# Fifteen routed blocks of 128 rows in place of all tokens through all experts

## The chip, the cores and the metric

The kernel runs as one program on the 8 cores of one Trainium2 chip, written engine by engine in Bass: each phase of the kernel gives every engine a queue of instructions, and semaphores order them. A batch of the input belongs to a pair of cores: both compute all of its 512 tokens and each stores two of the four tiles of 128 tokens that come out. The metric is the device time of the slowest core, in microseconds. The engines are named as the profile names them: PE (matrix products), PEld (its weight loads), DVE, ACT, POOL, SP (which here only starts transfers).

## The reference, cut to what matters

Four layers follow one another, each added to the stream `x` (4 batches of 512 tokens of 512 numbers) with a gate: a graph attention with a top-k mask, a mixture of experts, a cross attention, and attention with an MLP. The change is in the second:

```python
def _L0_ffn_ref(hidden_states, router_w, w_gate, w_up, w_down, sw_gate, sw_up, sw_down):
    E, TOP_K, H, HS = 8, 2, 256, 512
    logits = x @ router_w
    topk_w, topk_idx = jax.lax.top_k(softmax(logits), TOP_K)
    topk_w = topk_w / jnp.sum(topk_w, axis=-1, keepdims=True)
    g = jnp.einsum('td,edh->teh', x, w_gate)
    u = jnp.einsum('td,edh->teh', x, w_up)
    y = jnp.einsum('teh,ehd->ted', jax.nn.silu(g) * u, w_down)
    combine = jnp.zeros((T, E)).at[jnp.arange(T)[:, None], topk_idx].add(topk_w)
    routed = jnp.einsum('te,ted->td', combine, y)
    shared = (jax.nn.silu(x @ sw_gate) * (x @ sw_up)) @ sw_down
    return routed + shared
```

So each token needs two of the eight experts, and the shared network.

## The kernel before, in words

The phases are functions called in this order: phase_graph (L270), phase_moe (L655), phase_kv (L923), phase_attention (L1123), phase_mlp (L1678). Each engine runs its part of every phase in that order, so a phase begins on an engine when the engine's queue gets there. All orders are written out by hand.

Products are made to fp32 accuracy from fp32r operands: each operand is split into a high part and a rest, and three products are summed (high by high, rest by high, high by rest). A *unit* of weights is 128x3072 numbers, 1536 KB: gate (128x1024), up (128x1024) and down (128x1024), for 256 hidden columns. phase_moe has ten units: the eight experts, and the shared network in two halves. `unit_load` (L186) has SP load a unit into one of two raw buffers. ACT makes the high parts (`gate_up_hi` L202, two activations of 128x1024; `down_hi` L208, one), and the rests are subtracted by POOL (`gate_lo` L218) and DVE (`up_lo` L223, `down_lo` L228), into two buffers `w_hi` and `w_lo`.

The class `Units` (L519) is the loop over units. For each, on all 512 tokens: PE's `gate_up` (L537) makes 48 products of 128x512 for two groups of hidden columns, ACT's `silu` (L586) and DVE's `hidden` (L624) form the hidden layer, ACT's `hidden_hi` (L594) and DVE split it, PE's `down` (L571) makes 24 products, and DVE's `add` (L648) adds the four tiles to `x` times the token's coefficient for that expert: `moe_coefs`, zero where the expert was not chosen. PE's queue has gate_up of unit u+1 ahead of down of unit u. The buffers tie the engines: the high parts of unit u+2 are written once PE has read those of unit u.

At its start phase_moe normalises `x` and turns it (`xT_hi`, `xT_lo`), multiplies by the router weights (L749, L752, between two groups of the first unit), turns the logits (L759), and DVE finds the two best experts and their weights (L783 to L810), beside the first units' products.

Two other pieces lie in this phase. `AttentionWeights.load` (L847) has SP load four matrices of 1024 KB for the later attention, at the phase's start; `query_weights_hi` (ACT, L857, L865) and `query_weights_lo` (POOL, L868, L871) scale and split two of them in four parts, each part of four activations of 128x512 and one subtraction of 128x1024, beside the units 2 to 6. And `add_and_norm` (L240) with `layer_norm_scale` (L260) hands over to phase_kv: after each tile's last add DVE forms mean and variance, POOL the scale and offset (L264, L265), and ACT normalises the tile (L996), with which phase_kv begins.

PSUM is one array `bank` of eight banks of 128x512 numbers.

Of the kernel before, what the change touches and what calls it, by code (L numbers as in the profile page):

```python
# [17 lines left out]
P = 128  # L18
# [37 lines left out]
MOE_UNITS = E_ + 2  # L56
F_ = 2048
MLP_UNITS = F_ // UH
RAWS = 4
# [19 lines left out]
class Count:  # L79


    def __init__(self, sem):
        self.sem, self.value = sem, 0

# [17 lines left out]
def build_program(nc, i, out):  # L102


    with ExitStack() as ctx:
# [10 lines left out]
        def sem(name):  # L116
# [21 lines left out]
            raw_in=[sem(f"unit_raw{p}_arrived") for p in range(RAWS)],  # L138
            gate_h=sem("unit_gate_hi_ready"), gate_l=sem("unit_gate_lo_ready"),
            up_h=sem("unit_up_hi_ready"), up_l=sem("unit_up_lo_ready"),  # L140
            d_h=sem("unit_down_hi_ready"), d_l=sem("unit_down_lo_ready"),
            kv_in=sem("kv_weights_arrived"),
# [4 lines left out]
        g["raw"] += [over(f"unit_raw{p}", [P, UW], F32, "at_raw", (p - 2) * UW) for p in range(2, RAWS)]  # L147
# [29 lines left out]

def raw_of(u):

    if u < MOE_UNITS:  # L180
        return u % 2, u // 2
    v = u - MOE_UNITS
    return v % RAWS, v // RAWS + (MOE_UNITS // 2 if v % RAWS < 2 else 0)


def unit_load(sp, g, u):  # L186

    last = u - 2 if u < MOE_UNITS + 2 else u - RAWS if u >= MOE_UNITS + RAWS else -1
    for done in (g["gate_l"], g["up_l"], g["d_l"]):
        at_least(sp, done, last + 1)  # L190
    src = g["i"]["moe_w"][u] if u < MOE_UNITS else g["i"]["mlp_w"][u - MOE_UNITS]
    r, _ = raw_of(u)
    sp.dma_start(g["raw"][r][:], src).then_inc(g["raw_in"][r], 16)


def raw_ready(act, g, u):
    r, loads = raw_of(u)
    act.wait_ge(g["raw_in"][r], 16 * (loads + 1))
    return g["raw"][r]


def gate_up_hi(act, g, u):  # L202
    raw = raw_ready(act, g, u)
    for part, ready in ((GATE, g["gate_h"]), (UP, g["up_h"])):
        act.activation(g["w_hi"][u % 2][:, part], raw[:, part], ACT.Copy).then_inc(ready, 1)  # L205


def down_hi(act, g, u):  # L208
    act.activation(g["w_hi"][u % 2][:, DOWN], raw_ready(act, g, u)[:, DOWN], ACT.Copy).then_inc(g["d_h"], 1)  # L209


def rest(eng, g, u, part):

    return eng.tensor_tensor(g["w_lo"][u % 2][:, part], g["raw"][raw_of(u)[0]][:, part],  # L214
                             g["w_hi"][u % 2][:, part].bitcast(F32), ALU.subtract)
# [54 lines left out]
def phase_graph(sb, sem, g, att):  # L270
# [6 lines left out]
    def s_(name, shape, dt=F32):  # L277
        at = words[0]
        words[0] += -(-int(np.prod(shape[1:])) // 8) * 8
        return g["over"]("gr_" + name, shape, dt, "at_raw", at)  # L280
# [42 lines left out]
    g["graph_ln"], g["graph_x"], g["kv_ready"] = sem("moe_layer_norm_ready"), x_r, sem("kv_kv_ready")  # L323

    def sync(sp):
# [13 lines left out]
        unit_load(sp, g, 1)  # L339

# [58 lines left out]
    def gpsimd(pool):  # L399
# [7 lines left out]
        pool.memset(half[:], 0.5)  # L407
# [1445 lines left out]
```

## Time and profile before

| | |
|---|---|
| median of three runs | 451.86 us (451.08 to 452.47) |
| span of the profiled execution, slowest core | 449.1 us |
| spans of all cores | 444.6 to 449.1 us |
| PE busy | 361.1 us (80%), 1894 instructions |
| DVE busy | 275.5 us (61%), 627 |
| ACT busy | 212.8 us (47%), 365 |
| POOL busy | 141.2 us (31%), 324 |
| HBM read, written | 37.31 MB, 0.52 MB |

A profile is of one execution, on its slowest core. Its time runs from the span's start; the timed runs include what lies around the span. The clock columns give the granted clock of PE as a share of its full 2.4 GHz: 1.00 is the upper level and 0.50 the lower, 1.2 GHz.

### The profile page before, as it was taken

To read this page: it belongs to the slowest core of one execution; us is meant where nothing else is said; L and a number is where in the kernel's file an instruction comes from. 1 tells how busy PE (TensorE), PEld (TensorE's weight loads), DVE (VectorE), ACT (ScalarE), POOL (GpSimd) and SP (SyncE) were. 2 spreads that over 40 slices of the span, in tenths; PEclk is the share of its full clock that TensorE was granted. 3 is DMA by queue.
4 is the path that set the end of the run, shared out by engine and by line. 5 is a ranking of instruction groups with operands and counts; after the bars stand their busy time and mean duration, and the time that the engine had idled before them with its cause. 6 is when DMAs were issued, how large, how long until landed. Compare 5 with 4: busy or idle time off the path is not lost.

```text
span 449.1 us, 5557 instructions; the slowest of 8 cores (444.6 to 449.1 us)
## 1 busy us (share of the span) xinstructions
PE 361.1 (80%) x1894; PEld 306.6 (68%) x1894; DVE 275.5 (61%) x627; ACT 212.8 (47%) x365; POOL 141.2 (31%) x324
## 2 busy tenths in 40 slices
PE   3500005499999999999999989799759699999997
PEld 1100005378888888888888768589749699999995
DVE  0799994843845534634642868652676965775653
ACT  1388878635345544532312254752054654543520
POOL 1357774522023044050200044383042702432310
PEclk9855555679999999999999996599696978999999
DMA  5900000492332133033033000067950019433001
GB/s 132 326 7 1 1 1 0 104 302 113 142 140 89 54 140 129 12 140 142 0 142 140 0 1 0 2 206 148 212 101 2 1 31 339 193 144 139 1 1 47
DMA packets 10109, 42.95 MB, mean 96 GB/s; under 512 B 3050, under 2 KB 3498, under 8 KB 7082
## 3 DMA queue, kind: packets, MB, share of 16 engines
q1 hardware_dynamic: 9728, 40.27, 28.0%
q0 software_dynamic: 352, 2.33, 1.6%
q8 instruction: 15, 0.25, 0.2%
q14 instruction: 14, 0.11, 0.1%
HBM read 37.31 MB, written 0.52 MB: 84 GB/s over the span
## 4 chain that ended last, share of the span: by engine, by line
PE 67%; POOL 9%; DVE 7%; issue 5%; SPq 4%; DMA 4%; ACT 3%; POOLq 0%; DVEq 0%; ACTq 0%
PE bank L559 36%; PE bank L582 16%; PE bank L1368 3%; PE bank L1462 3%; DMA router_w<-in_router_w 2%; POOL gr_chosen L430 2%; POOL gr_low L431 2%; SPq L1239 2%; POOL gr_mid L433 2%; POOL gr_chosen L429 2%; DVE xT_hi L1219 2%; PE bank L1420 2%; PE bank L1447 1%; PE bank L976 1%; PE bank L880 1%
## 5 line engine op out<-in xcount | busy, mean ns | idle before, releaser
L214 POOL TENSOR_TENSOR unit_lo<-unit_raw,unit_hi 128x1024 fp32r<-128x1024 f32 x18 | 45.0, 2503 | 102.9 <-ACT unit_hi L205 102.9
L631 DVE TENSOR_TENSOR hidden<-bank,silu 128x512 f32<-128x512 f32 x28 | 19.2, 690 | 75.1 <-PE bank L559 42.5
L559 PE MATMUL bank<-xT_hi,unit_hi 128*128 128x512 f32 x160 | 63.7, 398 | 1.4 <-DVE xT_lo L775 1.4
L559 PE MATMUL bank<-xT_lo,unit_hi 128*128 128x512 f32 x160 | 63.4, 396 | 0.0
L559 PE MATMUL bank<-xT_hi,unit_lo 128*128 128x512 f32 x160 | 63.2, 395 | 0.0
L214 DVE TENSOR_TENSOR unit_lo<-unit_raw,unit_hi 128x1024 fp32r<-128x1024 f32 x36 | 49.5, 1410 | 10.9 <-ACT unit_hi L209 10.7
L364 PE MATMUL bank<-ident,gr_sim 128*128 128x128 f32 x32 | 7.4, 424 | 46.9 <-DVE gr_sim L500 46.9
L582 PE MATMUL bank<-unit_hi,h_hi 128*128 128x512 f32 x112 | 43.6, 390 | 0.0
L582 PE MATMUL bank<-unit_lo,h_hi 128*128 128x512 f32 x112 | 43.6, 389 | 0.0
L582 PE MATMUL bank<-unit_hi,h_lo 128*128 128x512 f32 x112 | 43.6, 389 | 0.0
L601 ACT ACTIVATE h_hi<-hidden 128x512 fp32r<-128x512 f32 x28 | 17.6, 630 | 47.6 <-DVE hidden L631 47.6
L205 ACT ACTIVATE unit_hi<-unit_raw 128x1024 fp32r<-128x1024 f32 x36 | 36.0, 1048 | 8.0 <-DMA unit_raw<-in_moe_w 8.0
L592 ACT ACTIVATE silu<-bank 128x512 f32<-128x512 f32 x28 | 16.5, 594 | 48.7 <-PE bank L559 39.5
L364 PEld LDWEIGHTS bank<-ident,gr_sim 128*128 128x128 f32 x32 | 6.9, 329 | 47.5 <-issue 42.6
L392 ACT ACTIVATE gr_junk<-gr_sim,gr_mid 128x512 bf16<-128x512 f32 x48 | 34.7, 723 | 8.8 <-POOL gr_mid L433 8.8
L559 PE MATMUL bank<-ml_xT_hi,unit_hi 128*128 128x256 f32 x128 | 36.9, 289 | 0.0
L559 PE MATMUL bank<-ml_xT_hi,unit_lo 128*128 128x256 f32 x128 | 36.9, 288 | 0.0
L559 PE MATMUL bank<-ml_xT_lo,unit_hi 128*128 128x256 f32 x128 | 36.8, 287 | 0.0
L559 PEld LDWEIGHTS bank<-xT_hi,unit_hi 128*128 128x128 f32 x160 | 30.7, 192 | 8.5 <-DVE xT_lo L775 1.8
L645 DVE SCALAR_TENSOR_TENSOR x<-bank,moe_coefs,x 128x512 f32<-128x512 f32 x40 | 29.1, 748 | 10.8 <-PE bank L582 10.8
L559 PEld LDWEIGHTS bank<-xT_lo,unit_hi 128*128 128x128 f32 x160 | 30.7, 192 | 6.5
L559 PEld LDWEIGHTS bank<-xT_hi,unit_lo 128*128 128x128 f32 x160 | 30.7, 192 | 6.5
(283 smaller groups left out, 848.7 us busy)
## 6 DMA issues: line engine op xcount, KB each, us to landing
unit_raw<-in_moe_w SPq DMA_DIRECT2D x10, 1536.0 KB, 7.5
unit_raw<-in_mlp_w SPq DMA_DIRECT2D x8, 1536.0 KB, 7.6
at_K<-h_hi SPq DMA_DIRECT2D x8, 256.0 KB, 4.5
unit_hi<-in_values POOLq DMA_DIRECT2D x1, 1056.0 KB, 7.2
unit_lo<-in_values POOLq DMA_DIRECT2D x1, 1056.0 KB, 9.8
x<-in_x SPq DMA_DIRECT2D x4, 256.0 KB, 5.5
at_raw<-in_WqT SPq DMA_DIRECT2D x1, 1024.0 KB, 6.6
at_raw<-in_WkT SPq DMA_DIRECT2D x1, 1024.0 KB, 10.7
```

Source lines behind the costliest of these rows:

```text
L205: act.activation(g["w_hi"][u % 2][:, part], raw[:, part], ACT.Copy).then_inc(ready, 1)
L214: return eng.tensor_tensor(g["w_lo"][u % 2][:, part], g["raw"][raw_of(u)[0]][:, part], g["w_hi"][u % 2][:, part].bitcast(F32), ALU.subtract)
L364: last = pe.matmul(bank[:, t, q * P:(q + 1) * P], S[:, q, t * P:(t + 1) * P], ident[:], start=True, stop=True)
L392: act.activation(junk[:, t, :], S[:, t, :], ACT.Sign, bias=mid[:, t:t + 1], scale=-1.0, accum_out=cnt[:, t:t + 1]).then_inc(cnt_s, 1)
L559: last = pe.matmul(to, w[:, at:at + P], a[:, d, :], start=m == 0 and (k == 0 or not more), stop=m == len(passes) - 1 and not more)
L582: last = pe.matmul(g["bank"][:, 4 + at % 4, :], h[:, p, c * n + j * P:c * n + (j + 1) * P], w[:, GU + c * D:GU + (c + 1) * D], start=m == ...
L592: act.activation(g["sil"][:, q % 2, :], g["bank"][:, 2 * (q % 2), :], ACT.Silu).then_inc(self.sil_r, 1)
L601: act.activation(g["h_hi"][:, u % 2, at:at + 512], g["hid"][:, q % 2, :], ACT.Copy).then_inc(self.hhi_r, 1)
L631: dve.tensor_tensor(g["hid"][:, q % 2, :], g["bank"][:, 2 * (q % 2) + 1, :], g["sil"][:, q % 2, :], ALU.mult)\
L645: dve.scalar_tensor_tensor(x[:, t, :], g["bank"][:, 4 + (J * u + j) % 4, :], self.scale(u, t), x[:, t, :], ALU.mult, ALU.add).then_inc(sel ...
L1368: last = pe.matmul(to, w[:, c, o * P:(o + 1) * P], toks, start=n == 0, stop=n == len(passes) - 1)
L1462: last = pe.matmul(to, V(kt)[:, e, :], with_keys(part[e % PROBS], kt), start=e % 2 == 0 and kt == 0 and n == 0, stop=e % 2 == 1 and kt == ...
```

## The change

The layer norm, the router and the shared halves stay on all 512 tokens. The eight experts run on blocks of 128 rows. Each token is entered twice, once for each of its experts: 1024 entries. Expert e has the block e, and what of its entries goes over 128 goes to extra blocks; with 1024 entries there can be seven of these, and always 8+7 = 15 blocks are run, the unused rows being zero. Ranks of the entries within their expert are made by PE with triangular and all-one matrices, and DVE turns them into places and the extra blocks into weight addresses. POOL scatters the normalised tokens' rows to a cleared array in DRAM (eight indirect transfers), SP loads one block's rows at a time (`stage`), and stores its outputs to a second array (`store`), and at the end POOL gathers each token's two outputs (eight indirect transfers), which DVE adds with the token's weights. Units are renumbered: 0 and 16 are the shared halves, 1 to 8 the experts, loaded by SP, and 9 to 15 the extra blocks' weights, gathered by POOL (`load_extra`). During the blocks there are three raw buffers, and still two buffers of split weights (`buffer_of`).

In a block the rows are the stationary operand and gate and up stand side by side in one moving operand of 512 columns, so a block has 12 products of 128x512 for gate and up, and 6 for down, and PE turns the rows (4 small products) and the hidden layer (2). The attention weights are loaded at the kernel's start, after the first units; POOL's new constants stand in phase_graph. The query weights are made after the blocks, on ACT behind the last shared half's hidden layer, on POOL behind the gathers and ahead of `layer_norm_scale`. The MLP's first two loads wait for the last weighted add.

The core of the diff:

```diff
+def buffer_of(u):
+    return u % 2 if u < MLP_FIRST else (u - MLP_FIRST) % 2
...
 class Blocks:
...
+    def place(self, pool):
+        pool.wait_ge(self.cleared, 16)
+        self.routing.places_r.wait(pool, 1)
+        for t in range(T):
+            for k in range(TOP_K):
+                pool.indirect_dma_start(
+                    out=self.rows, out_offset=bass.IndirectOffsetOnAxis(ap=self.routing.at[:, k, t:t + 1], axis=0),
+                    in_=self.kept[t][:], in_offset=None).then_inc(self.placed, 16)
...
+    def gate_up(self, pe, b):
+        g, p = self.g, buffer_of(b + 1)
+        self.x_l.wait(pe, b + 1)
+        pe.wait_ge(g["gate_l"], b + 2)
+        pe.wait_ge(g["up_l"], b + 2)
+        self.hid_r.wait(pe, b - 1)
+        to = g["bank"][:, b % 2, :].rearrange("p (w n) -> p w n", w=2)
+        passes = [(a[b % 2], w[p], d) for d in range(DC) for a, w in
+                  ((self.xT_hi, g["w_hi"]), (self.xT_lo, g["w_hi"]), (self.xT_hi, g["w_lo"]))]
...
+    def split_gate_up(self, act, u):
+        self.gu_p.wait(act, u - 2)
+        gate_up_hi(act, self.g, u)
...
     def sync(sp):
         sp.wait_ge(g["graph_x"], T)
-        att.load(sp, g["i"])
-        for u in range(2, MOE_UNITS):
-            unit_load(sp, g, u)
+        unit_load(sp, g, 2)
+        unit_load(sp, g, 3)
+        unit_load(sp, g, 4)
+        for b in range(STAGED):
+            blocks.stage(sp, b)
+        for b in range(BLOCKS):
+            u = b + 5
+            if u <= LAST_SHARED and not is_extra(u):
+                unit_load(sp, g, u)
+            if b + STAGED < BLOCKS:
+                blocks.stage(sp, b + STAGED)
+            blocks.store(sp, b)
...
     def gpsimd(pool):
...
-        for u in range(MOE_UNITS):
-            gate_lo(pool, g, u)
-            if 3 <= u < 3 + QK_PARTS:
-                att.query_weights_lo(pool, u - 3)
+        gate_lo(pool, g, 0)
+        gate_lo(pool, g, 1)
+        blocks.place(pool)
+        gate_lo(pool, g, 2)
+        for b in range(BLOCKS - 1):
+            u = b + 5
+            if is_extra(u):
+                blocks.load_extra(pool, u)
+            gate_lo(pool, g, b + 3)
+        blocks.bring_back(pool)
+        for part in range(QK_PARTS):
+            att.query_weights_lo(pool, part)
         for t in range(T):
             layer_norm_scale(pool, g, t, ln_v, rstd, nmr, g["moe_ln"], step)
...
     def scalar(act):
...
+        for b in range(BLOCKS):
+            blocks.hidden_hi(act, b)
+            if b + 1 < BLOCKS:
+                blocks.silu(act, b + 1)
+            if b + 2 < BLOCKS:
+                blocks.rows_hi(act, b + 2)
+            if b + 1 < BLOCKS:
+                blocks.split_gate_up(act, b + 3)
+            blocks.out_ready(act, b)
+            if b + 1 < BLOCKS:
+                blocks.split_down(act, b + 3)
+
+        blocks.h_p.wait(act, BLOCKS)
+        units.silu(act, 1)
+        units.hidden_hi(act, 1)
...
+        for part in range(QK_PARTS):
+            att.query_weights_hi(act, part)
...
     def tensor(pe):
...
+        units.gate_up_group(pe, 0, 0, logits_turned)
+        routing.ranks(pe, bank[:, 6, :])
+        units.gate_up_group(pe, 0, 1)
+        routing.places_r.wait(pe, 2)
+        units.down(pe, 0)
+        units.hid_r.wait(pe, units.groups)
+        blocks.turn_rows(pe, 0)
+        blocks.turn_rows(pe, 1)
+        blocks.gate_up(pe, 0)
+        units.acc_r.wait(pe, T)
+        for b in range(BLOCKS):
+            if b + 1 < BLOCKS:
+                blocks.gate_up(pe, b + 1)
+            else:
+                blocks.hid_r.wait(pe, BLOCKS)
+                units.gate_up_group(pe, 1, 2)
+            blocks.turn_hidden(pe, b)
+            if b + 2 < BLOCKS:
+                blocks.turn_rows(pe, b + 2)
+            blocks.down(pe, b)
+        units.gate_up_group(pe, 1, 3)
+        blocks.y_r.wait(pe, BLOCKS)
+        units.down(pe, 1)
...
     def vector(dve):
...
+        routing.choose(dve, step, eids_f, at_f)
+        up_lo(dve, g, 1)
+        routing.find_places(dve, step, bank[:, 6, :])
+        units.product_group(dve, 0)
+        units.hidden_lo_group(dve, 0, 0)
+        down_lo(dve, g, 1)
+        units.product_group(dve, 1)
+        units.hidden_lo_group(dve, 0, 1)
...
+        for b in range(BLOCKS):
+            blocks.hidden_lo(dve, b)
+            if b + 1 < BLOCKS:
+                blocks.product(dve, b + 1)
+            if b + 2 < BLOCKS:
+                blocks.rows_lo(dve, b + 2)
+            if b + 1 < BLOCKS:
+                up_lo(dve, g, b + 3)
+                down_lo(dve, g, b + 3)
```

The functions of a block that are not shown are short. `turn_rows` waits for the staged rows and for rows_lo of block b-2; `rows_hi` (ACT) and `rows_lo` (DVE) split the turned rows, 128x512; `silu` (ACT) and `product` (DVE) form the hidden layer, 128x256, from one bank; `turn_hidden` turns it, `hidden_hi` (ACT) and `hidden_lo` (DVE) split it, 128x256; `down` adds six products into one bank, `out_ready` (ACT) copies it, 128x512, and `split_down` (ACT) is `down_hi` of unit u once down of block u-3 is done. `choose` is three operations of DVE, `find_places` sixteen in a chain, the first eleven to the tokens' places, `weighted` two multiply-adds a tile ahead of the shared half's.

## Rows read from the trace of the kernel before

**Rows 1.** Windows: us, then each engine's busy time (instructions), clock, DMA share, GB/s.

```profile
0.00:89.10 89.10, 23.16 (x67) 14.10 (x67) 66.55 (x272) 59.04 (x128) 47.27 (x244) 0.63 0.24 71
89.10:254.00 164.90, 164.90 (x716) 135.16 (x717) 81.59 (x124) 65.72 (x91) 31.84 (x13) 0.98 0.32 115
```

**Rows 2.** Chain of waits: start, length, engine, tile, line.

```profile
105.34 11.15 PE bank L559 x48
116.49 5.44 PE bank L582 x24
...
258.03 0.56 POOL rstd L264
...
258.89 0.82 ACT silu L996
...
259.75 0.66 PE bank L963 x4
```

**Rows 3.** Groups by line, 85 to 260 us: busy us, mean ns, idle before.

```profile
L559 PE MATMUL bank<-xT_hi,unit_hi 128*128 128x512 f32 x160 | 63.7, 398 | 1.4 <-DVE xT_lo L775 1.4
...
L645 DVE SCALAR_TENSOR_TENSOR x<-bank,moe_coefs,x 128x512 f32<-128x512 f32 x40 | 29.1, 748 | 10.8 <-PE bank L582 10.8
...
L205 ACT ACTIVATE unit_hi<-unit_raw 128x1024 fp32r<-128x1024 f32 x18 | 18.0, 1048 | 8.0 <-DMA unit_raw<-in_moe_w 8.0
...
L871 POOL TENSOR_TENSOR at_w<-at_raw,at_w 128x1024 fp32r<-128x1024 f32 x4 | 9.6, 2391 | 49.5 <-ACT at_raw L865 49.5
L865 ACT ACTIVATE at_raw<-at_raw,at_ln 128x512 f32<-128x512 f32 x8 | 5.3, 711 | 0.0
```

**Rows 4.** All instructions of lines 1523 and 1591: least, median, greatest ns.

```profile
L1523 ACT ACTIVATE silu<-bank x4: 383/383/385, 303.8 to 308.1; 128x256 fp32r<-128x256 f32 x4
...
L1591 DVE TENSOR_TENSOR hidden<-bank,silu x4: 424/425/425, 304.2 to 308.5; 128x256 fp32r<-128x256 f32 x4
```

**Rows 5.** Timeline of DVE, the router: start, length, line, operation.

```profile
107.11 0.18 DVE L783 COPY moe_logits<-bank 128x32 f32<-128x32 f32 x1
107.32 0.19 DVE L784 TENSOR_TENSOR moe_logits<-moe_logits,bank 128x32 f32<-128x32 f32 x1
...
108.81 0.17 DVE L794 CAST moe_at_f<-moe_best_at 128x8 f32<-128x8 uint32 x1
...
114.57 1.23 DVE L214 TENSOR_TENSOR unit_lo<-unit_raw,unit_hi 128x1024 fp32r<-128x1024 f32 x1
```

**Rows 6.** DMA issues: queue, count, KB each, us from issue to landing.

```profile
unit_raw<-in_moe_w SPq DMA_DIRECT2D x10, 1536.0 KB, 7.5
...
out<-x SPq DMA_DIRECT2D x2, 256.0 KB, 2.1
...
at_w<-in_query_rows POOLq DMA_DIRECT2D x1, 32.0 KB, 4.8
```

**Rows 7.** Timelines of DVE and POOL from 384 us; in brackets idle before.

```profile
384.69 4.55 DVE L214 TENSOR_TENSOR unit_lo<-unit_raw,unit_hi 128x1024 fp32r<-128x1024 f32 x2
...
385.08 3.08 POOL L214 TENSOR_TENSOR unit_lo<-unit_raw,unit_hi 128x1024 fp32r<-128x1024 f32 x1 [9.62 <-ACT unit_hi L205]
```

**Rows 8.** Windows of PE: us, PE busy (instructions), clock, DMA share, GB/s.

```profile
326.20:328.30 2.10, 0.07 (x2) 1.00 0.54 115
328.30:332.00 3.70, 3.61 (x26) 1.00 0.43 96
356.40:358.80 2.40, 0.01 (x1) 0.83 0.00 0
358.80:364.80 6.00, 6.00 (x32) 0.50 0.00 0
...
375.20:378.40 3.20, 3.20 (x17) 0.50 1.02 311
```

**Rows 9.** Line 1277, POOL's issue of a direct transfer: ns.

```profile
L1277 POOL DMA_DIRECT2D unit_lo<-in_values x1: 557/557/557, 293.4 to 293.4; - x1
```

**Rows 10.** Timeline of POOL: the idle stretch before 13.53.

```profile
13.53 1.05 POOL L411 TENSOR_TENSOR rstd<-var_eps,minus_half 128x4 f32<-128x4 f32 x1 [11.22 <-DVE var_eps L449]
```

More of the change, by code:

```diff
@@ L83, in __init__, with wait, mark, after @@
         self.sem, self.value = sem, 0
+class Signal:
+    def __init__(self, sem, before=0):
+        self.sem, self.before = sem, before
+    def wait(self, eng, value):
+        if value > 0:
+            eng.wait_ge(self.sem, self.before + value)
+    def mark(self, ins, by=1):
+        ins.then_inc(self.sem, by)
+    def after(self, value):
+        return Signal(self.sem, self.before + value)
 def linked(eng, count):
@@ L339, in sync @@
         unit_load(sp, g, 1)
+        g["blocks"].clear(sp)
+        att.load(sp, i)
     def tensor(pe):
@@ L407, in gpsimd @@
         pool.memset(half[:], 0.5)
+        pool.memset(g["blocks"].kept[0][:], 0.0).then_inc(g["zero_ready"], 1)
         step(pool.memset(g["minus_half"][:], -0.5))
+        g["constants"](pool, step)
         pool.wait_ge(lnst, 1)
@@ L519, with __init__ @@
 class Units:
-    def __init__(self, sem, tag, g, first, units, tiles, xT, scale, mod=None):
+    def __init__(self, sem, tag, g, items, tiles, xT, scale, mod=None, before=None):
         self.xT_hi, self.xT_lo = xT
-        self.g, self.first, self.units, self.tiles, self.scale, self.mod = g, first, units, tiles, scale, mod
+        self.g, self.items, self.units, self.tiles, self.scale, self.mod = g, items, len(items), tiles, scale, mod
         self.tokens = len(tiles) * P
@@ new lines, in __init__ @@
+        per_group, per_tile = (before.units * before.groups, before.units * len(before.tiles)) if before else (0, 0)
+        self.g_ps = before.g_ps.after(per_group) if before else Signal(sem(tag + "_gate_done"))
+        self.u_ps = before.u_ps.after(per_group) if before else Signal(sem(tag + "_up_done"))
+        self.sil_r = before.sil_r.after(per_group) if before else Signal(sem(tag + "_silu_ready"))
+        self.hid_r = before.hid_r.after(per_group) if before else Signal(sem(tag + "_hidden_ready"))
@@ L755, in tensor @@
[L755 to L768 removed]
+        pe.wait_ge(xt_l, T)
@@ L778, in vector @@
         down_lo(dve, g, 0)
-        up_lo(dve, g, 1)
-        units.hidden(dve, 0)
         both = bank[:, 5, 0:T * 2 * E_].rearrange("p (t k e) -> p t k e", k=2, e=E_)
```

585 lines of the change are left out of this document (417 added, 168 removed).

## The prediction

> **What bounds the kernel now.** I read the span cut into stretches first. From 89.10 to 254.00 us, the mixture of experts, PE is busy 164.90 of 164.90 us at a granted clock of 0.98 while DVE works 82, ACT 66 and POOL 32 us [rows 1]: this stage is bound by matmuls alone. The chain of waits says the same: a unit is 48 matmuls in 11.15 us and 24 in 5.44 [rows 2], 0.227 to 0.232 us each; the 0.40 that the groups by line give for one 128x512 product [rows 3] overlaps its neighbours, so I price products by the chain. Ten units of 16.3 us fill the stage. The stage ends where POOL's scale for the second tile lets ACT normalise it for the next stage, at 258.89 [rows 2]. The profiled execution is known by its span, 449.1 us; the median of the timed runs, 451.86, lies 2.8 above it, and I add that to every span below.
>
> **What is removed, and what a block needs.** 720 matmuls go. The two halves of the shared network keep 2x72; each of 15 blocks has 12+6 of the same width and 6 small products that turn rows and hidden layer. At 0.227 us a block is 18x0.227 = 4.1 us of PE, plus 6 turns at 0.17 (four of them in 0.66 [rows 2]), 1.0, and 0.5 that I put for filling the pipeline after its three waits (bounds 0 and 1.2, one product's 0.40 of length each): 5.6. The others need, per block: ACT three splits of 128x1024 at 1.05 [rows 3], two 256-wide operations at 0.38 [rows 4] and two 512-wide ones near 0.6: 5.1 us; DVE two splits at 1.23 [rows 5] and the small ones: 4.3; POOL one split, 2.4; DMA 2.1 MB, 1536 KB of it landing in 7.5 us and 256 KB in 2.1 [rows 6]. Were these free to overlap, 15 blocks would cost 84 us where eight units cost 130.
>
> **Why I don't take 5.6.** They are not free: only two buffers hold split weights. The products of block b+2 need unit b+3 split, its splits overwrite those of block b, and ACT's queue puts them behind hidden_hi(b), silu(b+1) and rows_hi(b+2), which wait for PE's products of b+1. In the units of before there were 16 us of matmuls to hide that chain; here are 5. From the end of turn_hidden(b), called T(b): ACT's hidden_hi 0.4, silu 0.4, rows_hi 0.6 (it starts at 0.7, behind PE's turn of those rows) bring it to 1.2 after pipelined starts; gate_hi ends at 2.2 and up_hi at 3.2 (two at 1.05 [rows 3]); POOL's gate_lo takes 2.4 from 2.35 to 4.75. DVE's up_lo could start at 3.2. Rows show what happens beside POOL's split: DVE's pair, 2x1.23 alone, took 4.55 us from 384.69, and ended 1.1 us after POOL's own split, which ran 385.08 to 388.16 and took 3.08 instead of 2.39 [rows 3, 7]. So the later one of two waits out the other: up_lo runs 4.75 to 5.95. PE starts at 6.0, 12x0.227 = 2.72, then turn_hidden(b+1) with its wait 0.5: the period P is 9.2 us (8.1 if up_lo is not held, 9.9 if both are stretched).
> The Trainium skill, "SBUF — State Buffer", section "Who interferes with whom", says that a DVE operation with two inputs in SBUF and a GpSimd operation exclude each other, the second to issue waiting for the first. The pair above agrees with it; the sum would be 9.2 by the rule, and 9.9 by a port shared in equal parts.
>
> **The clock.** In such a period PE rests 3.7 us (down(b) ends at 2.3, the next products start at 6.0). Rows show rests that kept the full clock (2.10 us, and 1.00 granted after it) and one of 2.40 in which it fell to 0.50 [rows 8]. I take it as lost in four blocks of five. Two such spells under load lasted 3.20 and 6.00 us at 0.50 [rows 8], and each costs half its length; a block's own products at that level last 5.1 us, so a loss costs 1.6 to 2.6, and I take 1.75, near the shorter. 0.8x1.75 = 1.4: P = 10.6 us, against a loss-free 9.2 and an always-low 12.1.
>
> **The start.** PE gets its input at 89.1, as before. The logits now come first: eight matmuls at the lower level, 12 gate matmuls and a turn: 96.9. DVE's chain from logits to the indices takes 1.9 us (107.11 to 108.98 [rows 5]); 98.8; choose adds 0.5, up_lo(1) 1.2 with PE's rank matmuls beside it, 100.5; then find_places, 11 dependent operations at 0.21 [rows 5] with 0.7 for the wider ones, and 5 more: places at 103.5, weights' places at 104.7. Only then DVE takes up the hidden layer of unit 0, in turns with ACT (product 0.7, split 0.6, rest 0.7, down_lo(1) 1.2, and again): 5.9 us, down(0) at 110.6. PE has been idle since 105.9, so its 24 matmuls take 8 rather than 5.4: 118.6. An add (0.75 [rows 3]), up_lo(2), down_lo(2) and rows_lo stand on DVE before the first block: 122.6. 24 matmuls, 5.4, a lost clock, 2.2 in both, and the turn: T(0) = 131 (129 with the clock).
> POOL's eight scatters run meanwhile. No indirect transfer stands in the trace; the nearest rows are POOL's plain issues at 0.56 us [rows 9], and I bound one by 0.56 and by POOL's whole split, 2.4, and take 1.1, twice the plain one, since it reads 128 addresses. 103.5+8.8 = 112.3, a landing of 2.1 to 4.8 [rows 6] and a staging of 2.1: about 119, covered by down(0). At 2.4 each the first block waits 9.6 us more.
>
> **What costs nothing.** POOL's constants (13 operations, about 4 us) stand where POOL was idle for 11.22 us before 13.53 [rows 10]; uncovered they would cost 4. Clearing 3.9 MB and loading 4.2 MB of attention weights go where DMA is 24% busy [rows 1], and nothing needs either before 81; uncovered, 6 to 15 us. Staging, storing and unit loads need 9 to 12 us of a queue's landing time a block but overlap on 16 engines, with three buffers; the gathered weights for blocks 8 to 14 are issued five units ahead, and two periods, 21 us, cover 7.5. The MLP's first loads start some 30 us later against the rest, and the stages between them and their use hide 7.6.
>
> **The tail.** T(13) = 131+13x10.6 = 268.8. The last period has a group of the shared half in place of a block: its gate weights' rests at 4.8, 24 matmuls 5.4, clock 1.8, turn 0.5, 12.5 in all: T(14) = 281.3. From there: down(14) 2.4, its copy 3.1, its store landed 5.3, eight gathers at 1.1: POOL free at 14.1. ACT ends the shared half's hidden layer at 9.4 and only then makes the query weights, 16 operations of which eight keep it busy for 5.3 us [rows 3]: 10.6, 20.0. POOL subtracts their four parts at 2.39 [rows 3], from 14.1 on: 23.7, and 24.7 with one collision as above. Before the change these eight splits lay beside matmuls that ran on; now layer_norm_scale, which waits behind them in POOL's queue, is what the next stage waits for. Two tiles at 0.75 (0.86 from one's start to its use [rows 2]): T(14)+26.2 = 307.5, against 258.9. PE has been idle some 10 us by then and starts at the lower level, 2.5 us (half of 5, within the spells of [rows 8]). Sum: 48.6+2.5 = +51; the span is 500 and the time 503 us.
>
> **The rivals.**
> A, the clock survives (P = 9.2, T(0) = 129, last step 10.8): T(14) = 259.4, the scale at 285.6, +26.7+2.5: 481 us. For it: a rest of 2.1 us did so. Against it: the rest here is 3.7.
> B, the other side: the splits keep pace with PE because ACT reaches them earlier than I count, and a block costs its PE work, 5.6. T(14) = 129+13x5.6+10.8 = 212.6, the scale 238.8: 434 us. It decides at P below 7.0. For it: no engine's own work exceeds 5.6. Against it: gate_hi, up_hi and their rests alone are 4.8 us in a row, plus 2.7 of products and 1.2 of ACT's queue, with POOL's split the longest and one-to-one behind ACT's.
> C, indirect transfers are dear (2.4 each on POOL): 9.6 at the start and 8x1.3 = 10.4 in the tail, 523 us.
> E, PE never regains the full clock among the blocks (P = 12.1: 2.6 for the products, 0.3 for the turns more than 9.2): 13x1.5 and 1.5 at the end, 524 us.
> The Trainium skill, "TensorE: Matmul & The Clock Gate", section "HAM oscillation — how this bites in real kernels", says that short bursts parted by waits can each run at half the clock; by that rule, E, 524 us. The trace bears it out in part: 375.20 to 378.40 is such a burst, yet 326.20 to 328.30 is a rest without loss [rows 8].
> That blocks don't come to run in place of the units is hardly possible: the number of blocks is fixed, 15 for any routing, and so is the work.
>
> **How the numbers follow.** Forecast 0.44, its own range 490 to 515 (P from 9.7 to 11.5); A 0.18; C 0.12; E 0.12; other slower ways 0.03; B 0.08; an outcome between B and A within 0.3% 0.03. 0.3%, about 1.4 us, is what a measurement of this kernel can tell from no change. Faster is B, 0.08; the same 0.03; slower the rest, 0.89. The range 472 to 530 holds the forecast, A down to a period of 8.5, C and E up to 12.6; it leaves out B and the ends, 0.15 in all.
>
> **What would show it.** Right: in the stage, PE busy near half, gaps of 3 to 4 us ended by DVE's rest of the up weights, that rest behind POOL's; block starts 10 to 11 us apart, the granted clock mixed; the end of the stage waiting on POOL behind query weights. Wrong: gaps ended by staging or by gathered weights (DMA is the bound), ends of gaps with up_lo at 1.2 us right behind up_hi, block periods under 8, or scatters over 2 us each.

## The result, and the profile after

The changed kernel takes 510.94 us (median of 4 runs, 508.40 to 513.36) against 452.17 before (451.08 to 454.14): a ratio of 1.129, with a 95% interval of 1.125 to 1.134. The forecast was 503 us, with 490 to 515 as the likeliest case's own range. The profile is of core 3, whose span is 506.7 us; the eight spans lie between 499.2 and 506.7. Where one die held a lower clock than the other in some runs of a version, the time given below is that of its other runs.

First the windows of the changed kernel, cut where on the median core the first block's hidden layer is turned, where the last but one is, and where the next stage begins; on core 3, whose rows these are, that comes 3 to 6 us later (us; busy time and instructions of PE, PEld, DVE, ACT, POOL; granted clock; DMA share; GB/s):

```profile
89.00:134.00 45.00, 33.22 (x118) 23.66 (x118) 22.00 (x59) 16.77 (x21) 16.01 (x12) 0.73 0.56 201
134.00:275.00 141.00, 91.33 (x320) 67.77 (x319) 67.05 (x66) 58.57 (x92) 37.36 (x20) 0.83 0.49 168
275.00:314.00 39.00, 25.87 (x97) 19.46 (x95) 20.96 (x15) 18.61 (x30) 19.50 (x13) 0.85 0.23 68
```

Where PE was busy for all of its stage [rows 1], it is now busy for 91 of the blocks' 141 us, at 0.83 of its clock, and no other engine is busy for half of it: a chain, not an engine, sets the length. The chain of waits shows one period of it (start, length, what):

```profile
191.45 0.18 ACT silu L955
191.74 0.45 issue
192.19 2.02 ACT unit_hi L262 x2
194.24 2.55 DVE unit_lo L271
196.79 0.28 issue
197.07 4.58 PE bank L948 x12
201.65 0.23 PE bank L969 x2
202.02 0.17 issue
202.19 0.18 ACT silu L955
```

From one silu to the next are 10.74 us: two splits, DVE's rest of the up weights, which takes 2.55 instead of 1.23 [rows 5], and 12 products, which take 4.58 instead of 12x0.227 = 2.72. The groups by line of the same stretch say that it is so in every block (134 to 275 us; busy us and mean ns; idle before them and what ended it):

```profile
L948 PE MATMUL bank<-unit_hi,bl_xT_hi 128*128 128x512 f32 x55 | 31.3, 569 | 43.5 <-DVE unit_lo L271 43.5
...
L271 DVE TENSOR_TENSOR unit_lo<-unit_raw,unit_hi 128x1024 fp32r<-128x1024 f32 x26 | 47.8, 1876 | 15.6 <-ACT unit_hi L262 15.6
L271 POOL TENSOR_TENSOR unit_lo<-unit_raw,unit_hi 128x1024 fp32r<-128x1024 f32 x13 | 30.6, 2356 | 92.4 <-ACT unit_hi L262 92.4
```

PE's idle time ahead of its products, 43.5 us over 13 blocks, ended on DVE's rests every time. POOL's own rest takes 2.36 us on average, no more than the 2.39 of a subtraction of that shape before [rows 3]: DVE alone is lengthened, so the two do not share a port in equal parts, the other case that the prediction named. For the runs together, and against the prediction, the landmarks of a run are best taken as the median of its eight cores, since the slowest core is another one in each run. T(b) is here the start of ACT's split of block b's hidden layer, the period is (T(13)-T(0))/13, the tail goes from T(14) to the normalising of the second tile, and the rest from there to the end of the span:

```
                                     input   T(0)  period  T(13)  T(14)   tail   rest  span
predicted (slowest core's terms)      89.1  131.0   10.6   268.8  281.3   26.2  192.7   500
before                                89.5     -      -       -      -      -   187.8  446.3
changed kernel                        89.7  133.6   10.84  274.3  284.4   29.1  188.4  503.1
splits one block earlier              89.8  134.2    7.54  232.0  240.7   28.9  189.2  458.2
POOL takes down's rest, DVE gate's    89.4  134.2    8.97  253.0  262.0   29.8  188.7  480.4
PE busy in its rests                  90.0  133.1    9.18  252.4  263.8   28.8  188.7  484.5
scales ahead of subtractions          90.1  132.9   10.85  273.9  284.0   21.4  195.7  504.4
large loads later                     90.0  133.1   10.85  274.7  284.8   29.0  188.3  503.2
early splits, five raw buffers        90.8  134.5    6.91  224.8  233.0   31.7  187.9  454.9
the same, subtractions spread         89.9  132.1    7.19  226.4  234.6   24.3  191.8  451.7
changed kernel, subtractions spread   90.4  133.4   10.83  274.4  284.5   21.4  190.4  497.2
shared halves first                   89.9  140.3    6.70  227.6  230.7   19.1  190.1  439.1
the same, half the weights loaded     89.7  140.2    6.42  223.2  226.4   19.3  190.8  436.3
shared halves first, stores freed     90.4  141.0    6.71  228.2  231.3   18.7  189.9  439.7
the same, DVE freed                   89.6  140.2    6.93  230.2  233.4   19.7  192.9  446.9
```

### The profile page after: what moved, and what is told of

Same layout as the page of the kernel before. It is cut to its first block, busy times and chain, and to the rows that moved or that the text cites. A ratio compares the mean times of both kernels' runs of the same rounds, so it can differ in the third digit from the quotient of the medians.

```text
span 506.7 us, 5340 instructions; the slowest of 8 cores (499.2 to 506.7 us)
## 1 busy us (share of the span) xinstructions
PE 341.9 (67%) x1686; PEld 280.0 (55%) x1686; DVE 300.3 (59%) x643; ACT 238.5 (47%) x414; POOL 183.3 (36%) x366
## 4 chain that ended last, share of the span: by engine, by line
PE 46%; DVE 16%; POOL 9%; ACT 9%; issue 8%; SPq 6%; DMA 5%; DVEq 0%; ACTq 0%; POOLq 0%
PE bank L948 14%; PE bank L624 12%; DVE unit_lo L271 7%; ACT unit_hi L262 5%; PE bank L654 4%; SPq L1683 4%; DVE x L1254 3%; DMA router_w<-in_router_w 3%; PE bank L1812 3%; PE bank L1906 2%; POOL gr_chosen L497 2%; POOL gr_low L498 2%; POOL gr_mid L500 2%; POOL gr_chosen L496 2%; PE bank L1891 2%
## 5 line engine op out<-in xcount | busy, mean ns | idle before, releaser
L271 DVE TENSOR_TENSOR unit_lo<-unit_raw,unit_hi 128x1024 fp32r<-128x1024 f32 x50 | 81.9, 1671 | 21.8 <-ACT unit_hi L262 17.0
L948 PE MATMUL bank<-unit_hi,bl_xT_hi 128*128 128x512 f32 x60 | 34.6, 577 | 44.1 <-DVE unit_lo L271 43.5
L262 ACT ACTIVATE unit_hi<-unit_raw 128x1024 fp32r<-128x1024 f32 x50 | 50.1, 1058 | 0.0
L948 PEld LDWEIGHTS bank<-unit_hi,bl_xT_hi 128*128 128x128 f32 x60 | 16.8, 280 | 53.4 <-issue 48.7
L948 PE MATMUL bank<-unit_hi,bl_xT_lo 128*128 128x512 f32 x60 | 32.7, 546 | 0.0
L948 PE MATMUL bank<-unit_lo,bl_xT_hi 128*128 128x512 f32 x60 | 32.5, 542 | 0.0
L266 ACT ACTIVATE unit_hi<-unit_raw 128x1024 fp32r<-128x1024 f32 x25 | 26.5, 1061 | 7.1 <-PE bank L654 7.1
L624 PEld LDWEIGHTS bank<-ml_xT_lo,unit_hi 128*128 128x128 f32 x128 | 24.9, 195 | 0.2
L654 PE MATMUL bank<-unit_hi,h_hi 128*128 128x512 f32 x48 | 20.7, 432 | 6.3 <-issue 6.3
L624 PEld LDWEIGHTS bank<-ml_xT_hi,unit_hi 128*128 128x128 f32 x128 | 24.7, 193 | 0.2
L624 PEld LDWEIGHTS bank<-ml_xT_hi,unit_lo 128*128 128x128 f32 x128 | 24.8, 194 | 0.0
## 6 DMA issues: line engine op xcount, KB each, us to landing
rows_by_expert<-bl_kept SPq DMA_DIRECT2D x1, 3840.0 KB, 28.9
```

The lines of the kernel that those rows point to most:

```text
L262: act.activation(g["w_hi"][buffer_of(u)][:, part], raw[:, part], ACT.Copy).then_inc(ready, 1)
L266: act.activation(g["w_hi"][buffer_of(u)][:, DOWN], raw_ready(act, g, u)[:, DOWN], ACT.Copy).then_inc(g["d_h"], 1)
L271: return eng.tensor_tensor(g["w_lo"][buffer_of(u)][:, part], g["raw"][raw_of(u)][:, part], g["w_hi"][buffer_of(u)][:, part].bitcast(F32), ...
L624: last = pe.matmul(to, w[:, at:at + P], a[:, d, :], start=m == 0 and (k == 0 or not more), stop=m == len(passes) - 1 and not more)
L654: last = pe.matmul(g["bank"][:, 4 + at % 4, :], a[:, h, c * n + j * P:c * n + (j + 1) * P], w[:, GU + c * D:GU + (c + 1) * D], start=m == ...
L948: last = pe.matmul(to, a[:, d, :], both, start=m == 0, stop=m == len(passes) - 1)
```

## The experiments

**The splits one block earlier.** When the products of block b+1 are done, the buffer of unit b+4 is free, but the changed kernel's queues split unit b+3 there:

```diff
-            if b + 1 < BLOCKS:
-                blocks.split_gate_up(act, b + 3)
+            if b + 4 <= LAST_SHARED:
+                blocks.split_gate_up(act, b + 4)
```

and the same for POOL's gate_lo and DVE's up_lo.

> The gate and up weights of a block are split one block earlier: each iteration of ACT, POOL and DVE handles unit b+4 where the changed kernel handles b+3 (its buffer is free then, since the products of block b+1 are done). Theory: the block period of 10.8 us is a chain, products of one block, then the splits and rests of the next unit, then the next products; an earlier split takes it off the path, the period falls to 6 to 7.5 us (PE's own 5.6, transfers 2.05 MB at 326 GB/s 6.3), and the time falls by 13 x 4 = 52 to about 459 us (450 to 470). Rival: the blocks are bound by how much the engines and transfers must do (a unit lands in 7.4 us, staged rows in 4.5): the period stays over 9.5 us and the time over 495.

Measured: 464.16 us, ratio to before 1.026 (1.020 to 1.031), and a period of 7.54: the time lies in the theory's range, the period just above it. So 3.3 us of the 10.84 were the queue order, by which a block's splits started only after the products ahead of them, and not the work. What came in its place, in the chain of waits of that kernel (core 0):

```profile
173.31 8.62 DMA unit_raw<-in_moe_w,ro_weights_at
...
188.62 8.71 DMA unit_raw<-in_moe_w,ro_weights_at
...
204.04 9.39 DMA unit_raw<-in_moe_w,ro_weights_at
```

A gathered unit is asked for when one of three buffers comes free, and lands 8.6 to 9.4 us later; in this stretch one such wait stands in two blocks.

**Who subtracts which rest.** In the blocks DVE took gate_lo and up_lo, POOL down_lo.

> In the blocks DVE subtracts the rests of gate and up one after the other, and POOL that of down, which is needed later. Theory: up's rest waits out POOL's rest of gate, 2.55 us instead of 1.23; without that wait the rests end at 4.7 us instead of 6.0 after the turn, the period falls from 10.8 to about 9.6 and the time by 16 to about 495 us (489 to 500). Rival: DVE's longer operation is not due to POOL at work; then two rests in a row on DVE take 3.7 us or more after gate's high part, nothing is won, and the time is 508 to 520.

Measured: 490.03 us (one run) and a period of 8.97. The groups by line of that kernel (core 6, 134 to 250 us):

```profile
L271 POOL TENSOR_TENSOR unit_lo<-unit_raw,unit_hi 128x1024 fp32r<-128x1024 f32 x12 | 28.4, 2370 | 89.3 <-ACT unit_hi L266 89.3
L271 DVE TENSOR_TENSOR unit_lo<-unit_raw,unit_hi 128x1024 fp32r<-128x1024 f32 x24 | 28.3, 1222 | 3.1 <-ACT unit_hi L262 3.1
```

With POOL's rest at another time DVE's falls from 1876 ns to 1222, though the operation is the same. The period fell by 1.87 us where 1.2 were expected. On the median core PE's rest ahead of the 12 products went from 3.35 us to 2.20, which is what was expected, and the products themselves from 4.66 to 3.9: after the shorter rest they lost less to the clock, and that is the surplus.

**PE kept busy.** After each block's down products but the last, 26 products into an unused half of a bank:

```diff
             blocks.down(pe, b)
+            if b + 1 < BLOCKS:
+                for _ in range(FILLERS):
+                    pe.matmul(bank[:, 4 + b % 2, 256:512], xT_hi[:, 0, 0:P], xT_hi[:, 0, 0:256], start=True, stop=True)
```

> After the down products of each block but the last PE makes 26 products of 128x256 that nothing reads, 3 us, in the rest before the next block's products. Theory: the lower clock costs 1.4 to 1.6 us a block; with PE at work in the rest the granted clock among the blocks is 1.00, the period 9.3 us and the time 490 to 494. Rival: the fillers cost PE what they give back, or the clock is not what lengthens the products: period 10.8 or more and 508 us or more.

Measured: 492.21 us, ratio 1.088 (1.069 to 1.107), a period of 9.18. The windows among the blocks of the kernel with fillers:

```profile
134.00:250.00 116.00, 106.41 (x635) 91.18 (x636) 66.76 (x65) 57.45 (x89) 38.11 (x20) 1.00 0.59 204
```

and two rests and their products in the changed kernel (PE busy, granted clock, DMA share, GB/s):

```profile
182.90:186.30 3.40, 0.12 (x1) 1.00 0.58 236
186.30:190.90 4.60, 4.57 (x14) 0.63 0.53 110
...
215.00:218.30 3.30, 0.00 (x1) 0.89 0.38 150
218.30:223.80 5.50, 5.50 (x14) 0.50 0.59 155
```

The granted clock goes from 0.83 to 1.00 and the period falls by 1.66 us. All of it is in the 12 products, which take 3.00 us in every block where they took 4.66 (means of 13 blocks, median core). In the rests of 3.2 to 3.4 us that PE had before, the granted clock was still 0.89 to 1.00; it is lower in the products after them, 0.50 to 0.66 of the full one. The Trainium skill, "TensorE: Matmul & The Clock Gate", section "HAM oscillation — how this bites in real kernels", describes short bursts parted by waits that run at half the clock. The changed kernel agrees in kind, with part of most bursts at the lower level: on core 3 the 12 products take 3.0 us in one block, as with the clock at 1.00, 5.5 in three, as in the window at 0.50, and 4.3 to 4.6 in the nine others; and its period is 10.84, not the 12.1 that the lower level throughout would give.

**The tail: scales ahead of the subtractions.** In POOL's queue `layer_norm_scale` of the four tiles moved ahead of the four `query_weights_lo`.

> On POOL the layer norm's scales of the four tiles stand ahead of the four subtractions of the query weights. Theory: in the tail the four subtractions, 9.30 us back to back, hold DVE's weighted add (9.89 us instead of 0.75) and so the statistics and the scale; in the new order the second tile is normalised 9 us earlier and the time is 502 us (500 to 504). Rival: the query weights are late for the attention instead, which gives the 9 us back: 509 to 513.

Measured: 510.08 us, ratio 1.127 (1.111 to 1.143): no gain. The tail is shorter by 7.7 us and the rest longer by 7.3. What the tail had been in the changed kernel, timelines of DVE and of POOL:

```profile
303.47 10.65 DVE L1254 SCALAR_TENSOR_TENSOR x<-bl_back,moe_w,x 128x512 f32<-128x512 f32 x2
```
```profile
304.26 9.30 POOL L1313 TENSOR_TENSOR at_w<-at_raw,at_w 128x1024 fp32r<-128x1024 f32 x4
```

Two weighted adds that take 1.52 us elsewhere took 10.65: the second, which began with POOL's four subtractions, ended 0.6 us past their end. With the scales first, POOL's timeline has the same four elsewhere:

```profile
312.69 0.19 POOL L322 TENSOR_TENSOR nmr<-minus_mean,rstd 128x1 f32<-128x1 f32 x1
312.83 9.28 POOL L1313 TENSOR_TENSOR at_w<-at_raw,at_w 128x1024 fp32r<-128x1024 f32 x4
322.06 1.08 POOL L1485 TENSOR_TENSOR kv_sim_rstd<-kv_sim_var,minus_half 128x1 f32<-128x1 f32 x2
```

The cross attention's own scale, L1485, now waits for them; the variance that it reads was ready at 316.76. My rival named the attention as the place where the gain would be lost; it was the stage in between, in POOL's queue.

**The subtractions spread.** One behind the scales, two behind the cross attention's additions, one behind its last scales.

> The changed kernel with only the spread of the four subtractions. Theory: with the scales first, 9 us were won in the tail and lost again where POOL's four subtractions stood in front of the cross attention's own POOL work (9.28 us); spread over idle stretches they cost 0 to 2 us: 502 us (500 to 505). Rival: ACT's query weights, still ahead of the first normalise, hold the phase by as much: 508 or more.

Measured: 503.12 us (502.15 to 504.08), ratio 1.112 (1.104 to 1.120): the tail is 21.4 us as with the scales first, and the rest grows by 2.0 instead of 7.3, as the theory had it.

**Large loads later.** SP waits for the first small loads and the second unit before the clearing and the attention weights.

> SP starts the clearing of the rows and the loads of the attention weights only when the first small loads and the second unit have landed. Theory: in the changed kernel these large transfers delay the first small ones (the router weights landed 13.5 us after their issue, 11.5 before the change), and all of the graph phase starts 2.8 us later; that comes back: the blocks' phase gets its input 2.5 to 3 us earlier, 508 us. Rival: the later start is another thing (POOL's constants, a slower core): no difference.

Measured: 509.32 us, and the input of the stage at 90.0 instead of 89.7. The expectation fell. On core 3, from which it was taken, the stage's input came at 92.2 in the changed kernel and 89.3 before; over the eight cores the median moved by 0.2, so it was that core's start and nothing of the kernel.

**Five raw buffers, and the spread with them.** Two more raw buffers under the attention weights, which are then loaded during the last blocks; and the same with the subtractions spread.

> On top of the earlier split: five raw buffers for units instead of three (two lie where the attention weights stand, which are loaded after the last of them is read, during the last blocks), loads issued seven units ahead instead of five, and the later start of the large loads. Theory: with the splits early, the blocks wait for gathered weights (8.6 to 9.4 us each, issued only when a buffer of three comes free), a period of 7.9 us; with five buffers it falls to 6.3 to 7 us (2.05 MB a block at 290 to 326 GB/s), and the time from 464 to 448 us (440 to 453). Rival: the transfers themselves are at their limit, with eight cores loading at once: the period stays over 7.5 us and the time over 457.

> As the kernel with five buffers, and POOL's four subtractions of the query weights spread over its idle stretches: one behind the scales of the four tiles, two behind the cross attention's additions, one behind its last scales. Theory: the weighted adds are no longer held (9 us) and the cross attention's own POOL work isn't either: 9 us less than the kernel with five buffers, about 438 us, below the kernel before. Rival: each piece holds a DVE or POOL operation of the next phase, and half or all is given back: 444 to 450.

Measured: the first took 458.57 us (one run), with a period of 6.91; the second 454.41, ratio 1.007 (1.003 to 1.010), with 7.19. The blocks of the two are alike, so 0.3 us of period is what two executions differ by. The buffers gave 0.4 to 0.6 us a block and the spread 4 us of the time (7 of the tail), where 9 were expected. The first theory hit the period and missed the time: it started from a period of 7.9 where the median core has 7.54, and the attention weights now lengthen the tail (31.7 us instead of 28.9). The chain of the second (core 3):

```profile
139.27 8.68 DMA bl_rows<-rows_by_expert
...
177.93 11.68 DMA bl_rows<-rows_by_expert
197.50 9.88 DMA bl_rows<-rows_by_expert
...
238.16 6.81 DMA outputs_by_expert<-bl_out
```

Rows of 256 KB, 4.5 us from issue to landing in the changed kernel, now take 7.3 (medians) and 8.7 to 11.7 where the chain waits for them; the DMA engines are 0.99 busy with 332 GB/s from 185 to 190 us, while the second of these is on its way. The store took 6.8 instead of 2.0, after attention weights that SP had issued from 224.80 on.

**Shared halves first.** Both shared units became units 0 and 1, ahead of the blocks, so PE has products while rows are scattered and staged; four raw buffers, early splits, the spread.

> A version put together from the runs: splits one block earlier, four raw buffers, the four subtractions spread, and both halves of the shared network ahead of the blocks (units 0 and 1, the blocks' weights from unit 2 on), so that PE works on the second half while the rows are scattered and staged; two of the attention matrices are loaded during the last blocks, the others early. Theory: against the kernel with five buffers 5.5 us of shared products and 3 us of adds leave the tail, and the stores there no longer wait behind 4.2 MB (4.6 us): 455 - 10 = 445 us (440 to 449), under the 451.5 of before. Rival: the blocks are at the limit of the transfers (300 GB/s and a period of 7 us), so that what ends late at the start ends late at the end, and the first block is delayed by the products put ahead of it: 451 to 458.

Measured: 447.14 us, ratio to before 0.991 (0.987 to 0.994), in the theory's range. T(0) is 8 us later than with five buffers and the spread, T(14) 4 us earlier, and the tail 5.2 us shorter. This version is faster than the kernel before by 0.9% (0.6 to 1.3).

**Half the weights.** The same kernel with 768 KB a unit from the fifth on, so that half of what these units compute with is left over from earlier ones.

> The kernel with the shared halves first, but from the fifth unit on only half of each unit's row of weights is transferred (768 KB instead of 1536; the other half keeps older numbers, so the blocks' results are not the reference's). Theory: its period of 6.7 us is set by the transfers, which move 2.05 MB a block at 306 GB/s while staged rows land in 9 to 12 us instead of 2 to 4; with 1.3 MB a block the period falls to 5.6 to 6.1 us (PE's 5.6, ACT's 5.1) and the time by 13 x 0.8 = 10 to 437 us (433 to 441). Rival: ACT's queue or DVE, held by POOL, sets the period: it stays over 6.4 us and the time over 444.

Measured: 440.16 us, ratio 0.973 (0.967 to 0.980), and a period of 6.42. The time fell by 7.0 us, into the theory's range, but the period by 0.28 only, a third of what was expected, and no more than like blocks differed by above. The single gaps from T(b) to T(b+1) show more than their mean (us, medians of eight cores; the third kernel is the last one below):

```
block b                     0    1    2     3    4    5    6    7    8    9    10   11   12
shared halves first         8.6  5.5  9.0   6.0  6.6  6.5  6.5  6.5  6.5  6.5  6.5  5.5  6.3
half the weights loaded     7.8  5.5  6.3   6.1  6.6  6.5  6.5  6.5  6.5  6.5  6.5  5.5  6.3
stores freed, DVE freed     8.6  5.5  10.8  6.1  5.5  5.5  8.1  8.2  5.5  5.5  6.2  6.3  5.6
```

Half the transfers shorten the first four gaps, by 3.4 us, and leave the 6.5 of the even stretch as it was: there the rival is right. Four even periods of core 4, in the kernel with the shared halves first and then with half the weights (busy time of PE, PEld, DVE, ACT, POOL; granted clock; DMA share; GB/s):

```profile
168.00:194.00 26.00, 20.00 (x92) 15.62 (x92) 24.27 (x22) 18.37 (x29) 13.49 (x8) 1.00 0.89 300
166.00:192.00 26.00, 20.06 (x97) 15.94 (x96) 24.75 (x21) 18.44 (x29) 13.54 (x9) 1.00 0.63 189
```

DVE is busy for 24 to 25 of 26 us in both. Of the 7.0 us, 4.1 are the median core's, in the medians of the runs, and 2.5 the slowest core's distance from it, which falls from 5.2 to 2.7. What lengthens DVE's work, its timeline and POOL's in the kernel with the shared halves first show (core 4):

```profile
190.65 4.45 DVE L270 TENSOR_TENSOR unit_lo<-unit_raw,unit_hi 128x1024 fp32r<-128x1024 f32 x2 [0.77 <-ACT unit_hi L261]
195.03 0.41 DVE L987 TENSOR_TENSOR bl_hT_lo<-bank,bl_hT_hi 128x256 fp32r<-128x256 f32 x1
...
197.57 4.02 DVE L270 TENSOR_TENSOR unit_lo<-unit_raw,unit_hi 128x1024 fp32r<-128x1024 f32 x2 [1.21 <-ACT unit_hi L261]
```
```profile
190.46 2.42 POOL L270 TENSOR_TENSOR unit_lo<-unit_raw,unit_hi 128x1024 fp32r<-128x1024 f32 x1
```

DVE's two rests take 4.0 to 4.5 us instead of twice 1.23 [rows 5], held by POOL, and the hidden layer's rest stands right behind them.

**Stores freed, and then DVE freed too.** The query weights' matrices loaded early and the two others after the gathers; then, on top, DVE with gate's and up's rests and POOL with down's.

> The kernel with the shared halves first, but the two matrices of the query weights are loaded in the graph phase and the two that are needed later only after the gathers of the outputs; the fourth raw buffer lies where those stand. Theory: the store of block 12 waited 9.2 us behind 2 MB of attention weights in SP's queue, which held the copy of block 14; that goes, 7 us of the tail, and the time falls from 448 to 441 us (439 to 444). Rival: the tail ends with the gathers and adds whatever the stores do, or the late matrices hold the next phase: 446 to 450.

> The kernel with the stores free, and in the blocks DVE subtracts the rests of gate and up, POOL that of down. Theory: halving the transfers moved the period only from 6.7 to 6.4 us, so most of it is the engines: DVE's pair of rests takes 4.0 to 4.9 us instead of 2.5 beside POOL's rest of gate, and the rest of the hidden layer waits behind it; with no rest of POOL's beside the pair, the period falls to 6.2 to 6.4, where the transfers (2.05 MB at 326 GB/s, 6.3) take over, and the time by 4 to 6 us, to about 442 (439 to 444). Rival: transfers already set most of the period: it stays at 6.6 or more and the time at 446 or more.

Measured: 446.02 us for the first, ratio 0.985 (0.979 to 0.992), an interval that overlaps that of the shared halves first, so its gain over that one isn't shown; its tail is 18.7 us instead of 19.1, where the theory had 7 less. The second lost: 453.69, ratio 1.001 (0.997 to 1.006), a period of 6.93. Its rests were free, in the timeline of DVE on core 4, and its chain of waits was not; the third fence is the window of the wait in that chain:

```profile
196.79 2.36 DVE L270 TENSOR_TENSOR unit_lo<-unit_raw,unit_hi 128x1024 fp32r<-128x1024 f32 x2 [0.25 <-ACT unit_hi L261]
```
```profile
179.91 14.11 DMA bl_rows<-rows_by_expert
194.02 0.04 issue
194.06 1.12 PE bank L924 x4
```
```profile
180.00:194.00 14.00, 6.84 (x32) 4.91 (x30) 5.05 (x8) 5.71 (x10) 6.80 (x5) 0.98 0.99 299
```

Staged rows of one block landed 14 us after their issue, and the DMA engines were busy all that time. With DVE free, five gaps that were 6.3 to 6.6 are 5.5 to 5.6, near the 5.6 of PE's own work in the prediction, but two that were 6.5 are 8.1 and 8.2, and the one after block 2 is 10.8. So in the even stretch DVE's wait for POOL sets the 6.5; that the transfers set the mean of 6.9 without it fits the busy DMA engines, but half the transfers with DVE free, which would show it, was not run. Why the rest behind the tail is 3 us longer here is open.

## Why the prediction was right, and where it was off

**The mechanism of the blocks** was as predicted: PE's rests end with DVE's rest of up, which waits out POOL's. The loss-free period of the sum is 9.2 against 9.18 with PE kept busy, up's rest 2.75 from the end of its high part to its own (3.2 to 5.95) against 2.55, the clock 1.4 against 1.66, the whole 10.6 against 10.84. The clock's term is too small in its share and not in its price: 1.75 a loss was put, and 1.7 was lost, but in nearly every block and not in four of five. Of the signs, PE busy near half did not come: it was busy for 65% of the stage, and the sum's own terms, 5.6 and 1.4 in 10.6, make 66%. Rival A, the clock that survives, is what the fillers made of the kernel. Rival B, the other side, decided at a period below 7.0 and needed queues that reach the splits sooner: the kernel as changed did not have them, but one index more in each of three queues brought the period to 7.54, and more buffers to 6.91. The rival's argument against itself, that split and rest are 4.8 us in a row, was true and did not matter, since two blocks' chains can overlap.

**The start** is off by 2 us from input to T(0), 43.9 us against 41.9, on the median core, and by 4.2 on core 3. The failed step is that the scatter lies under down(0). On core 3 the places came 14.0 us after the input (14.4 predicted) and down(0) started at 20.6 (21.5 predicted), but the rows were late, and PE idle for 5.70 us between down(0) and the turn of the first rows. The chain there:

```profile
107.10 1.30 POOL rows_by_expert L876
...
115.56 0.96 POOL rows_by_expert L876
116.52 0.27 issue
116.79 5.76 DMA rows_by_expert<-bl_kept,ro_at
122.57 4.28 DMA bl_rows<-rows_by_expert
126.98 1.10 PE bank L919 x4
```

The eight scatters, the last of them within the chain's 5.76, took 10.65 us (8.8 in the sum; their mean is 1.096, as priced, and 0.27 lies between two), from 0.9 after the places on. The rows landed 4.8 us after the last one's end, 5.76 after its start: the upper bound of the sum [rows 6]. The staging took 4.28 where I took the 2.1 of a store: a load was priced by a store, and the median of all 15 stagings is 4.5. Then the first rows had still to be turned and split, 2.5 us until 129.48, which the sum had under other work. Rival C is out: an indirect transfer costs POOL about a microsecond, 0.96 to 1.46.

**The last step** is too dear by 2.4 us (10.1 against 12.5): on core 3 its 24 products began 4.2 us after T(13) (4.8 in the sum) and took 5.73, at a granted clock of 1.00, where the sum had 5.4 and 1.8 for the clock; PE's rest ahead of them was 1.6 us, half of the others.

**The tail** is 29.1 against 26.2: its first part was right and its end wrong. On core 3 the gathers began 5.5 us after T(14) (5.3 in the sum), and POOL's four subtractions ended at 24.5, where the sum had 23.7, and 24.7 with the 1.0 that I gave for one collision. The failed step is that the scale then waits for POOL alone, 1.5 us to the second tile; it took 6.2. POOL's four ran back to back, and DVE, once held, was held by all four; what the scales read, DVE could only make after them, with the third tile's adds ahead of the second's variance, and POOL waited for DVE twice, 1.76 and 1.94 us:

```profile
315.32 0.57 POOL L321 TENSOR_TENSOR rstd<-var_eps,minus_half 128x1 f32<-128x1 f32 x1 [1.76 <-DVE var_eps L311]
318.49 0.55 POOL L321 TENSOR_TENSOR rstd<-var_eps,minus_half 128x1 f32<-128x1 f32 x1 [1.94 <-DVE var_eps L311]
```

With the subtractions moved, the same adds take 1.52 to 1.54 us. The Trainium skill, "SBUF — State Buffer", section "Who interferes with whom", says that the pair of ports that the two share is an exclusive lock, and that whoever issues first has it for the whole instruction. The trace agrees and goes further: the pair passed from one POOL instruction to the next for 9.30 us, and DVE's add, which began at 304.25, took 9.89 instead of 0.75. The sum counted one such collision in the tail, and not four in a row with DVE's work behind them.

**After the stage** I had 2.5 us for a cold clock; the rest grew by 0.6 only.

Signed, on median cores: input and start +2.6, period 13x0.24 = +3.1, last step -2.4, tail +2.9, together about +6 at the normalising of the second tile (313.5 against 307.5). The rest is 4.3 shorter than summed: 2.4 because its base was core 2 and not the median, 1.9 because of the clock. That +6 and -4 partly cancel is luck. The remaining difference to 510.94 lies in the spread of the spans, of which the slowest counts (3.6 us above the median in this profile, 2.8 before), and in the profiled execution being the fastest of the four, 508.40.

**Costs put at nothing.** The clearing and the early attention loads cost nothing by the experiment that moved them. The MLP's later loads don't show in the rest. That one block's staging hides under two others' work held for the changed kernel, not for the faster versions.

## What to carry to other kernels

Work that falls to half does not bring a stage to half when the queues were ordered for long items: count what each engine's queue puts between freeing a buffer and refilling it, in periods of the new, shorter item, and move the refill up by one before anything else. A DVE operation with two operands in SBUF beside POOL's subtractions is priced at POOL's remaining run, all its instructions in a row included, wherever the two can meet, in the tail as in the loop. A gain in one stage is only kept if the work moved off it lands in a gap: the four subtractions cost 7 to 8 us in each of two places and 2 when spread. And a mean period can hide stalls: the gaps one by one told DVE's steady 6.5 us from the few late transfers, which the mean of 6.7 did not.

## What was not expected of the hardware

In rests of PE of 3.2 to 3.4 us the granted clock was 0.89 to 1.00 while they lasted, and in the products after them 0.50 to 0.66; before the change a rest of 2.40 had already shown the fall [rows 8]. An indirect scatter of 128 rows takes POOL 0.96 to 1.46 us to issue, and the next follows 0.27 later; a gather of 1536 KB by row addresses lands in 7.0 us (median), no worse than a direct load's 7.4. Rows of 256 KB that land in 4.5 us (median) with a period of 10.8 take 6.8 to 7.3 where units are loaded every 7, and up to 14.1.
